# First expert layer with its units on the partitions, its weights copied per tile as the stationary side

## What was changed

The first layer's matmul has its sides exchanged: blocks of 128 x 128 of W1 are loaded as weights, the turned rows (128 columns) are moved, and `ps_h` comes out with 128 units of the layer on the partitions and tokens along the row. The expert's W1 is copied for each tile, two tiles ahead, into one of two buffers in place of `lnt`: one half by VectorE, the other by ScalarE. The first bias is then one value per partition and block, and is added over all 1,024 elements in one instruction; gelu writes straight to what the second layer loads. `ps_h` and the hidden buffer are doubled. The turn of the hidden values, its copy, the pick matmul and the spreading of the bias ahead of the loop are gone; the second bias is read broadcast to all partitions into `res0` and added to the gathered rows by VectorE.

```diff
+                        sp.dma_start(keep["res0"][:, :, :], io["b2"].partition_broadcast(P)).then_inc(sems["bias_in"], 16)
...
+        b1_t, b2_all = keep["b1_t"], keep["res0"]
...
+        w1_now = [keep["lnt"][:, :, :].rearrange("p t c -> p (t c)")[:, k * CT * H:(k + 1) * CT * H].rearrange("p (t h) -> p t h", h=H)
+                  for k in range(2)]
+        hid_t = [keep["vals_t"][:, k, :, :] for k in range(2)]
...
+        ps_h = [ps(f"ps_h{k}", [P, 2, HALF]) for k in range(2)]
...
+        def tiles(eng, tile):
+            tile(0, first=True)
+            with eng.Fori(0, (TILES - 3) // 2) as p:
+                tile(2 * p + 1, parity=1)
+                tile(2 * p + 2)
+            tile(TILES - 2, parity=1, ahead=False)
+            tile(TILES - 1, next_tile=False, ahead=False)
...
+                def weights(i, k, first=False):
+                    e = expert(i)
+                    if not first:
+                        dve.wait_ge(pe_hid, i - 1)
+                    nc.vector.tensor_copy(w1_now[k][:, 0, :], w1[:, bass.ds(e, 1), 0, :].rearrange("p o n -> p (o n)")).then_inc(v_w1, 1)
...
+                def biased(i, k):
+                    e = expert(i)
+                    dve.wait_ge(pe_hid, i + 1)
+                    blocks = flat(ps_h[k]).rearrange("p (k n) -> p k n", n=P)
+                    nc.vector.tensor_tensor(blocks, blocks,
+                                            b1_t[:, bass.ds(e, 1), :].rearrange("p o (k n) -> p (o k) n", n=1).to_broadcast([P, KC, P]),
+                                            ALU.add).then_inc(v_biased, 1)
...
+                    e = expert(i)
+                    dve.wait_ge(t_in, 16 * i + 16)
+                    nc.vector.tensor_tensor(t_rows[:, :], t_rows[:, :], b2_all[:, bass.ds(e, 1), :].rearrange("p o n -> p (o n)"),
+                                            ALU.add).then_inc(v_rows, 1)
                     dve.wait_ge(pe_ys, i + 1)
                     if not first:
                         dve.wait_ge(out_stored, 16 * i)
-                    dve.wait_ge(t_in, 16 * i + 16)
+                    dve.wait_ge(v_rows, i + 1)
                     nc.vector.tensor_tensor(ys[:, :], ps_y[:, 0:C], t_rows[:, :], ALU.add).then_inc(v_ys, 1)
...
+                def tile(i, parity=0, first=False, next_tile=True, ahead=True):
+                    if ahead:
+                        weights(i + 2, parity)
                     if next_tile:
-                        biased(i + 1)
+                        biased(i + 1, 1 - parity)
                     if ahead:
-                        dve.wait_ge(pe_hid, 2 * i + 4)
                         tokens(i + 2)
                     result(i, first)
...
+                weights(0, 0, first=True)
+                weights(1, 1, first=True)
                 tokens(0)
-                biased(0)
+                biased(0, 0)
                 tokens(1)
...
+                def first_layer(i, k, first=False):
+                    pe.wait_ge(v_w1, i + 1)
+                    pe.wait_ge(a_w1, i + 1)
+                    if not first:
+                        pe.wait_ge(a_gelu, i - 1)
                     pe.wait_ge(v_xs, i + 1)
-                    for half in range(2):
-                        cols = slice(half * HALF, (half + 1) * HALF)
+                    for c in range(KC):
                         for t in range(CT):
-                            last = nc.tensor.matmul(ps_h[:, half, :], xs_c[:, t, :],
-                                                    w1[:, bass.ds(e, 1), t, cols].rearrange("p o n -> p (o n)"),
-                                                    start=(t == 0), stop=(t == CT - 1))
...
+                            last = nc.tensor.matmul(ps_h[k][:, c // 4, c % 4 * P:(c % 4 + 1) * P], w1_now[k][:, t, c * P:(c + 1) * P],
+                                                    xs_c[:, t, :], start=(t == 0), stop=(t == CT - 1))
+                    last.then_inc(pe_hid, 1)
+                def second_layer(i, k, first=False):
...
-                                                w2[:, bass.ds(e, 1), k, :].rearrange("p o n -> p (o n)"),
-                                                start=False, stop=(k == KC - 1))
+                    pe.wait_ge(a_gelu, i + 1)
+                    for c in range(KC):
+                        last = nc.tensor.matmul(ps_y[:, 0:C], hid_t[k][:, c, :],
+                                                w2[:, bass.ds(e, 1), c, :].rearrange("p o n -> p (o n)"),
+                                                start=(c == 0), stop=(c == KC - 1))
                     last.then_inc(pe_ys, 1)
...
+                def tile(i, parity=0, first=False, next_tile=True, ahead=True):
                     if next_tile:
-                        first_layer(i + 1)
+                        first_layer(i + 1, 1 - parity, first)
                     if ahead:
                         tokens(i + 2)
-                    second_layer(i, first)
...
+                    second_layer(i, parity, first)
...
+                pe.wait_ge(v_experts, 1)
+                first_layer(0, 0, first=True)
                 tokens(1)
...
+                def weights(i, k, first=False):
+                    e = act.value_load(texp_i[0:1, bass.ds(i, 1)], min_val=0, max_val=E - 1)
                     if not first:
...
+                        act.wait_ge(pe_hid, i - 1)
+                    nc.scalar.activation(w1_now[k][:, 1, :], w1[:, bass.ds(e, 1), 1, :].rearrange("p o n -> p (o n)"),
+                                         ACT.Copy).then_inc(a_w1, 1)
+                def gelu(i, k, first=False):
+                    act.wait_ge(v_biased, i + 1)
+                    if not first:
+                        act.wait_ge(pe_ys, i - 1)
+                    nc.scalar.activation(hid_t[k].rearrange("p k n -> p (k n)"), flat(ps_h[k]), ACT.Gelu).then_inc(a_gelu, 1)
+                def tile(i, parity=0, first=False, next_tile=True, ahead=True):
+                    if ahead:
+                        weights(i + 2, parity)
+                    if next_tile:
+                        gelu(i + 1, 1 - parity, first)
...
+        "w1": get("L1_ffn_W1"), "b1_t": get("L1_ffn_b1").reshape(E, KC, P).transpose(2, 0, 1), "w2": get("L1_ffn_W2"), "b2": get("L1_ffn_b2"),
```

More of the change, by code:

```diff
@@ L1041, in res_load @@
     sp.dma_start(keep[f"res{b % 2}"][:, :, :], io["r_scr"][b].rearrange("(j p) c -> p j c", p=P)).then_inc(sems[f"res_in{b % 2}"], 16)
-def bias_rows(keep):
-    return keep["res0"][:, :, :].rearrange("p j c -> p (j c)")[0:2 * E, 0:H + C]
-TABLE_CONSTS = (("expert_no", [P, E]), ("region", [P, E]), ("expert_of", [P, 1]), ("steps128", [P, TB]), ("tile_no", [P, TILES]))
+TABLE_CONSTS = (("expert_no", [P, E]), ("region", [P, E]), ("steps128", [P, TB]), ("tile_no", [P, TILES]))
 def rows_out(pool, io, keep, sems, b):
@@ L1102, in _ @@
                     sp.dma_start(keep[name][:, :], io[name]).then_inc(sems["table_in"], 16)
-                for name in ("bias_mask", "row_expert"):
-                    sp.dma_start(keep[name][:, :], io[name]).then_inc(sems["bias_in"], 16)
+                sp.dma_start(keep["b1_t"][:, :, :], io["b1_t"]).then_inc(sems["bias_in"], 16)
                 for b in range(B):
@@ L1309, in expert_phase @@
         ident = keep["ident"]
[L1310 to L1314, removed]
+        expert_no, region, steps128, tile_no = (keep[n] for n, _ in TABLE_CONSTS)
+        b1_t, b2_all = keep["b1_t"], keep["res0"]
         count, ntile, end = sb("count", [P, E]), sb("ntile", [P, E]), sb("end", [P, E])
@@ L1321, in expert_phase @@
         texp, texp_i = sb("texp", [P, TILES]), sb("texp_i", [P, TILES], I32)
-        pick_all, pick = sb("pick_all", [2 * E, TILES]), sb("pick", [2 * E, P], F32R)
-        bias1 = keep["lnt"][:, :, :].rearrange("p t c -> p (t c)")[:, 0:E * H].rearrange("p (e h) -> p e h", h=H)
-        expert_pick = sb("expert_pick", [2 * E, E, P], F32R)
         xs, xs_c = sb("xs", [P, C + 1]), sb("xs_c", [P, CT, P])
-        flat_vals = keep["vals_t"][:, :, :, :].rearrange("p t j c -> p (t j c)")
-        hid, hid_c = flat_vals[:, 0:H], flat_vals[:, H:2 * H].rearrange("p (k n) -> p k n", n=P)
+        w1_now = [keep["lnt"][:, :, :].rearrange("p t c -> p (t c)")[:, k * CT * H:(k + 1) * CT * H].rearrange("p (t h) -> p t h", h=H)
+                  for k in range(2)]
+        hid_t = [keep["vals_t"][:, k, :, :] for k in range(2)]
         ys = sb("ys", [P, C])
@@ L1335, in expert_phase @@
         t_rows, pause = sb("t_rows", [P, C]), sb("pause", [P, 5])
-        ps_h, ps_t = ps("ps_h", [P, 2, HALF]), ps("ps_ht", [P, 2, HALF])
+        ps_h = [ps(f"ps_h{k}", [P, 2, HALF]) for k in range(2)]
         ps_x, ps_y = ps("ps_x", [P, HALF]), ps("ps_y", [P, HALF])
@@ L1345, in expert_phase @@
         v_step, v_pad, v_start = sem("v_step2"), sem("v_pad"), sem("v_start")
[L1346 to L1351, removed]
-        all_consts = 16 * len(TABLE_CONSTS)
-        spread_from = [ps_h, ps_t]
```

(103 more changed lines are left out.)

## The computation

```python
def _L1_ffn_ref(x, Wr, br, W1, b1, W2, b2):
    E, D, H = (8, 256, 1024)
    xt = x.reshape(-1, d)
    routes = jnp.argmax(jax.nn.softmax(xt @ Wr + br, axis=-1), axis=-1)
    def expert_step(acc, inp):
        w1, bb1, w2, bb2, e = inp
        h = jax.nn.gelu(xt @ w1 + bb1, approximate=False)
        y = h @ w2 + bb2
        return (acc + y * (routes == e)[:, None], None)
    ...
# t = t + ffn(layer_norm(t))
```

## Baseline

| what | value |
|---|---|
| time, median of 3 (lowest to highest) | 1369.21 us (1366.96 to 1370.71) |
| the profiled execution: its time, its span | 1372.98 us, 1371.1 us |
| TensorE busy, whole span | 1279.4 us (93%) |
| VectorE, ScalarE, GpSimd busy, whole span | 727.4, 429.6, 214.6 us |
| from 1200 to 1300 us: TensorE, VectorE, ScalarE, GpSimd busy | 100.00, 41.89, 12.14, 37.53 us, granted clock 1.00 |
| second layer (L1590), 16 passes of 256 columns, in the chain of waits | 3.65 us a tile |
| turn of the rows (L1562), 2 passes, in the chain of waits | 0.22 us a tile |
| router (L1199), 128 x 128 weights, 8 columns moved: weight load, median of 128 | 192 ns |
| first layer (L1571), weight load | 0.19 us |
| gelu (L1633), 128 x 1024; bias (L1508), 128 x 512; result (L1524), 128 x 256 | 1024, 699, 424 ns |
| gather of residual rows (`t_rows`): median from issue to landing | 2.8 us |

### One profiled run, no edit

The page is one execution under the profiler, slowest core; times in us unless marked ns, Lnnn a source line. Parts: engine busy times, 40 slices in busy tenths (PEclk is TensorE's granted clock), DMA queues, the critical chain, the costliest instruction groups (busy, mean ns, idle before and its releaser), DMA issues. The chain is left out here.

```text
span 1371.1 us, 20357 instructions
## 1 busy us (share of the span) xinstructions
PE 1279.4 (93%) x6154; PEld 735.9 (54%) x6155; DVE 727.4 (53%) x1621; ACT 429.6 (31%) x474; POOL 214.6 (16%) x426
## 2 busy tenths in 40 slices
PE   6999999987999999999999999989749999999996
PEld 3677676663444444444444434348626666666664
DVE  3265545445666666666666666608634444444442
ACT  1321221211355555555555555532121111111110
POOL 0011030202000000000000000000542333333332
PEclk8899999896999999999999999999659999999998
DMA  6112353131542442442442422046331111111110
GB/s 189 54 24 93 154 138 123 62 142 74 182 124 65 121 123 62 123 123 62 123 123 62 123 62 62 9 145 215 103 96 39 47 49 46 46 46 46 46 46 27
DMA packets 88692, 123.26 MB, mean 90 GB/s; under 512 B 44432, under 2 KB 64864, under 8 KB 88144
## 3 DMA queue, kind: packets, MB, share of 16 engines
q1 hardware_dynamic: 75952, 79.91, 20.3%
q0 software_dynamic: 11888, 39.74, 8.7%
q10 hardware_dynamic: 816, 3.15, 0.7%
HBM read 75.26 MB, written 44.06 MB: 87 GB/s over the span
## 5 line engine op out<-in xcount | busy, mean ns | idle before, releaser
L215 DVE TENSOR_REDUCE s_nmax<-h_ps_m 128x1 f32<-128x512 f32 x488 | 314.3, 686 | 178.3 <-PE h_ps_m L209 177.7
L929 ACT ACTIVATE h_expd<-h_ps_e 128x1024 f32<-128x1024 f32 x256 | 262.1, 1024 | 237.1 <-PE h_ps_e L947 232.3
L963 PE MATMUL h_ps_o<-h_expd,h_ones 128*32 128x512 f32 x1024 | 270.7, 604 | 0.0
L963 PE MATMUL h_ps_o<-h_expd,s_vh 128*32 128x512 f32 x1024 | 270.7, 604 | 0.0
L1590 PE MATMUL ps_y<-w,vals_t 128*128 x624 | 145.1, 386 | 0.0
L1571 PE MATMUL ps_h<-w,xs_c 128*128 x312 | 143.2, 602 | 0.7 <-DVE xs_c L1515 0.7
L1633 ACT ACTIVATE vals_t<-ps_h 128x1024 f32<-128x1024 f32 x39 | 40.0, 1024 | 290.2 <-DVE ps_h L1508 290.2
L578 PE MATMUL a_ps_v<-a_val,a_expd 128*128 128x257 f32 x512 | 123.4, 396 | 5.1 <-ACT a_expd L456 4.5
L1590 PEld LDWEIGHTS ps_y<-w,vals_t 128*128 128x128 f32 x624 | 115.3, 190 | 19.1
L578 PEld LDWEIGHTS a_ps_v<-a_val,a_expd 128*128 128x128 f32 x512 | 100.4, 198 | 26.1 <-ACT a_expd L456 6.5
L963 PEld LDWEIGHTS h_ps_o<-h_expd,s_vh 128*32 128x32 f32 x1024 | 38.8, 108 | 93.5 <-issue 93.2
(11 more groups left out here) (204 smaller groups left out, 1623.3 us busy)
## 6 DMA issues: line engine op xcount, KB each, us to landing
w<-in_w POOLq DMA_DIRECT2D x16, 1024.0 KB, 6.6
qk_scr<-a_head_hi SPq DMA_DIRECT2D x16, 512.0 KB, 2.6
qk_scr<-a_head_lo SPq DMA_DIRECT2D x16, 512.0 KB, 3.6
xs<-xs_scr SPq DMA_DIRECT2D x39, 128.5 KB, 2.1
a_x_t<-in_x_t POOLq DMA_DIRECT2D x4, 1024.0 KB, 10.1
r_scr<-a_res POOLq DMA_DIRECT2D x4, 1024.0 KB, 5.5
v_scr<-res SPq DMA_DIRECT2D x4, 1024.0 KB, 3.9
s_vh<-v_scr SPq DMA_DIRECT2D x32, 128.0 KB, 2.6
```

Of the source, the lines that this page charges most:

```text
L215: self.nc.vector.tensor_reduce(self.nmax[k][:, nb, half:half + 1], ps_m[:, half, :], AX.X, ALU.max, negate=True).then_inc(self.v_max, 1)
L929: nc.scalar.activation(expd[:, m % RING, :], flat(ps_e[m % 2]), ACT.Exp, scale=SCALE).then_inc(a_exp, 1)
L963: mm = nc.tensor.matmul(ps_o[k][c:c + D, :], w, expd[:, m % RING, half * HALF:(half + 1) * HALF], start=(m == 0), stop=(m == NB - 1))
```

## Measured

Change in run time: -3.4%.

| | before | after |
|---|---|---|
| time, median of 4 | 1368.34 us (1366.96 to 1370.71) | 1322.62 us (1319.53 to 1324.62) |
| ratio, 95% interval | | 0.9662 (0.9638 to 0.9686) |
| span of the profiled execution | 1371.1 us | 1317.7 us |
| from the first turn of rows of the expert phase to the end | 350.2 us | 302.2 us |
| period of a tile in TensorE, mean of 37 | 8.49 us | 7.25 us |

The kernel became 45.7 us faster by the medians. The two profiled executions differ by 53.4 us, 48.0 of them in the expert phase.

The account below looks back on a forecast made before the run. TensorE was taken to bound the expert phase: period 8.49 - 0.87 - 0.31 + 0.37 = 7.68 us, saving 31 us over 38 periods, plus 4 us at the ends: 1369 - 35 = 1334 us, between 1322 and 1352.

Parts of the forecast that it names:

- two terms of the period: In TensorE's tile period, forecast at 7.68 us: the pick matmul's 0.31 us removed and the first layer's 3.8 us.
- the ends of the phase: Ahead of and behind the expert loop: first gelu's wait, last turn and its copy go, saving another 4 us.
- TensorE alone bounds the phase: Expert phase: the chain of waits runs through TensorE alone, 8.49 us per tile; the other engines wait in every tile.
- The turns are worth 0.87 us, the pick 0.31 us: TensorE's chain in each tile: removing the turns saves 0.87 us and removing the pick matmul 0.31 us.
- The short passes are paced by their weight loads: First layer: 32 passes of 128 columns follow their loads at 0.119 us, 3.8 us in place of 3.44.
- The way to the other side: First layer: loads don't overlap short passes, so 6.1 us, period 10.0 us, kernel about 1423 us; chance of slower 0.11.
- Another 4 us from start and end: Outside the loop's periods: first gelu's wait ahead, last turn and its copy behind go, saving another 4 us.
- The copies and adds fit into idle time: Each expert tile: new work fits idle time, about 4 us of 7.7 on VectorE and 2 of 7.7 on ScalarE.
- GpSimd's ring: Expert loop, result's add through next gather to the next result: nearest new bound, 6.5 us, should stay just hidden.

## Looking back

### Why the prediction was right, and where its terms were off

The kernel went from 1368.3 to 1322.6 us, ratio 0.966. Forecast were 1334 us, between 1322 and 1352: the direction and the mechanism came out, but the gain was 45.7 us and not 35, and the median lies only 0.6 us inside the range (one of the four executions, 1319.5 us, lies outside). That it fell inside is in part luck: two terms of the period were off in the same direction, together by 16 us, where the lower end of the range is 12 us below the forecast; the ends of the phase, forecast too well, gave 1.7 us back.

The main cause is that TensorE, busy without a gap in the expert phase, lost two pieces of work in each of 39 tiles: the turns of the hidden values (0.87 us) and the pick matmul (0.50 us). The exchange of the sides, which makes the turns unnecessary, costs TensorE 0.13 us a tile. The pick went because VectorE now adds the second bias to the gathered rows; that does not need the exchange, so by these prices 0.50 of the 1.24 us net could be had with the old sides too (no run did that with the bias added). The period, the time from one tile to the next, fell from 8.49 to 7.25 us, which over 37 periods is 45.7 us.

- *TensorE alone bounds the phase, so what leaves it is gained in full.* Right. With eight idle turns put back into each tile of the changed kernel it took 1353.7 us, the period grew by exactly 0.87 us, and the phase by 32.6 us.

- *The turns are worth 0.87 us, the pick 0.31 us.* The first held, the second was mis-sized: this is 0.19 us of the 0.43 us a tile by which the forecast period of 7.68 us was too long. The kernel before with only the pick left out had a period of 7.99 us, 0.50 us less, and took 18.4 us less. The pick's piece in the chain of waits is 0.31 us, but behind it the second layer's first weight load ran in the open, from the moment of its first pass, and the second layer took 3.65 us; without it the load starts 0.11 us ahead, under the pass before, and the layer takes 3.46 us. The clue stood in the rows: 8 passes of 512 columns took 3.44 us, so 16 of 256 should take 3.44 us too, and the chain gave them 3.65. Why the load isn't drawn ahead behind the pick (its operands are 16 partitions of fp32r, the others 128 of float32) stays open; no run varied it.

- *The short passes are paced by their weight loads, 0.119 us apart, so the first layer takes 3.8 us.* The mechanism was right, the size too high: 3.57 us, the other 0.24 us a tile. The step that failed is the reading of the row. The 0.119 came from 16 loads of the router, with 8 columns moved, as (1.97 - 0.19)/15. The first of those loads starts 0.22 us ahead of the second, since a pass of 256 columns of the matmul before lies between them; the fourteen from the second on span 1.64 us, (1.64 - 0.19)/13 = 0.112 us apart, and 32 x 0.112 = 3.57 us is what was measured. With 64 columns moved in the first layer in place of 128 the 32 passes still took 3.52 us and the loads stayed 0.112 us apart, so the columns don't set the pace; but the columns' own pace (3.44 us for the 8 long passes, 0.1075 us per 128 columns) lies only 0.004 us under it. 128 columns is just where load and pass balance. That it is the size of the load that counts, and not a fixed cost of each load, no run shows. The Trainium skill's "TensorE: Matmul & The Clock Gate", section "LDWEIGHTS (loading the stationary operand)", gives a load as its columns divided by 1.2 in ns, an estimate of 107 ns for 128; the trace shows 0.112 us from load to load, 5% more, while the single load lasts 0.19 us in its row. Restoring the old sides alone gave a period of 7.11 us and 1318.9 us, so the exchange by itself is a cost of 0.14 us a tile, about 5 us.

- *The way to the other side: a load does not overlap so short a pass, the first layer takes 6.1 us and the kernel 1423 us.* Did not happen: load rows of 0.19 us start 0.112 us apart, so each overlaps passes and the next load. The duration of a load in the trace is not its price; the distance between starts is.

- *Another 4 us from start and end.* 2.3 us: 1.5 ahead of the loop and 0.8 behind it. Ahead, the wait for the first gelu went, but TensorE then waits until 1024.80 us for the second tile's turned rows, whose copy VectorE makes after the bias add. Behind, the last result waits about 2 us for its gathered rows (its second layer is over at about 1304.4 us, the result is added at 1306.41), since GpSimd issues that gather only after the result before.

- *The copies and adds fit into idle time, about 4 us of VectorE and 2 of ScalarE a tile; GpSimd's ring, from a result's add over the scatter and the next gather to the next add, takes 6.5 us and stays hidden.* Right. With the weights copied for two tiles only, the kernel took 1322.4 us, the period stayed 7.25 us and the phase 302.3 us against 302.2. In the steady part VectorE is busy 43% and ScalarE 28% of the time, 3.1 and 2.1 us a tile. From one result's add to the add on the gathered rows it is 6.1 us and about 0.6 more to the next result, against 7.25, so VectorE still waits 0.74 us for TensorE. The copy does delay GpSimd: its small instructions average 258 ns with the copies and 195 without, its scatter issues 1186 and 1007. The Trainium skill's "SBUF — State Buffer", section "SBUF: two separate sides", says that VectorE and GpSimd share a pair of ports under an exclusive lock, held for the whole instruction; the trace agrees: between 1060 and 1280 us 15 of 122 `pause` instructions take 0.70 us, each of them beside VectorE's copy, and no short one lies beside it. The run without copies left out ScalarE's too, but no long `pause` lies beside one of those.

The two misses in the period have one sign: 0.19 us (pick) and 0.24 us (3.81 less 3.57) a tile, 16 us over 38 tiles, less the 1.7 us missing from the ends. That leads from a forecast gain of 35 us to about 49, against the 48.0 of the expert phase in the profiled pair and 45.7 by the medians.

### What to carry to other kernels

When one engine is full, price a piece of it by the period with and without it, not by its own duration: here a 0.31 us matmul cost 0.50, because the next weight load ran in the open behind it, and the sum of passes times their pace (3.44 us against 3.65 in the chain) would have shown it. To find the pace of the loads, leave out the first of a merged row, which may have run ahead behind a longer pass: that alone separates 0.119 from 0.112. To choose the stationary side of a float32 matmul, compare the distance between loads (0.112 us here for 128 x 128) with the time of a pass (0.1075 us for 128 columns): down to 128 columns the exchange is nearly free, and below that the loads set the time. An exchange pays by what it makes unnecessary, here the turn back of the result, and not by itself.

### What the runs showed of the hardware

A weight load of 128 x 128 float32 shows as 0.19 us and is repeated every 0.112 us, whether 8 (router), 64 or 128 columns follow; halving the columns from 128 saved 0.05 us in 32 passes, all of it in the first. A float32r matmul of 16 x 256 ahead of float32 ones left the next load uncovered and cost 0.19 us beyond its own 0.31. And a VectorE copy of 128 x 1024 float32 from SBUF to SBUF (0.69 us) kept a GpSimd instruction that otherwise takes 0.19 us at 0.70 us, while in the kernel before a 1.22 us copy from PSUM to SBUF (at 1201.49 us) left one beside it at 0.20 us.
